# Narrow attention: order of the first groups, zero matmuls in its head, ternary weights on GpSimd, a second bank for the last quad

### What is the reference?

```python
def _L1_xattn_ref(q, k, v, Wq, bq, Wk, bk, Wv, bv, Wo, bo):      # 16 heads of 8 channels
    query, key_, value = (_split_heads(t) for t in (q @ Wq + bq, k @ Wk + bk, v @ Wv + bv))
    logits = jnp.einsum('bhqd,bhkd->bhqk', query, key_) / jnp.sqrt(8.0)
    out = jnp.einsum('bhqk,bhkd->bhqd', jax.nn.softmax(logits, axis=-1), value)
    return out.transpose(0, 2, 1, 3).reshape(B, S, H * d) @ Wo + bo

def weight_quant(w):                     # used in the feed-forward block that follows
    scale = 1.0 / jnp.clip(jnp.mean(jnp.abs(w)), 1e-05)
    return jnp.clip(jnp.round(w * scale), -1, 1) / scale
```

### Which lines change?

The quads are taken in another order: group 0 of sequences 0 and 1 first, so that the second transfer is waited for at step 4 and not at step 2. TensorE runs 7 zero matmuls behind the mean of the weights, then row scores 0 and 1, then 11 more zero matmuls ahead of row scores 2. weight_scales moves ahead of the first maxima, and the six ternary instructions move from VectorE to GpSimd, behind its last spread. The last quad's sums and transposes use bank 2, and its values are issued one iteration sooner, without the wait for the quad ahead of it.

```diff
--- before.py
+++ after.py
@@ -2531,21 +2531,27 @@
         oc_ready, oc_turned, rsum_ready, on_ready, on_turned, ont_ready = (r.sem(n) for n in (
             "oc_ready", "oc_turned", "rsum_ready", "on_ready", "on_turned", "ont_ready"))
         y_psum, y_ready, dve_steps = (r.sem(n) for n in ("y_psum", "y_ready", "dve_steps"))
-        all_ones, magnitudes, magnitude_psum, mean_taken = (r.sem(n) for n in (
-            "all_ones", "magnitudes", "magnitude_psum", "mean_taken"))
+        all_ones, magnitudes, magnitude_psum, mean_taken, wscale_ready, pool_steps = (r.sem(n) for n in (
+            "all_ones", "magnitudes", "magnitude_psum", "mean_taken", "wscale_ready", "pool_steps"))
         bank = [g.psum[:, i, :] for i in range(8)]
         q_pair, k_pair, v_pair = (g.psum[:, i:i + 2, :] for i in (2, 4, 6))
         score_pair = [q_pair, k_pair]
-        o_cols, turn_cols = bank[7][:, 0:SEQ], bank[7][:, SEQ:]
+
+        quad_bank = lambda u: bank[2] if u == QUADS - 1 else bank[7]
+        o_cols, turn_cols = lambda u: quad_bank(u)[:, 0:SEQ], lambda u: quad_bank(u)[:, SEQ:]
         row_banks = [bank[0], bank[1], bank[6]]
 
-        place = lambda n: (n // 2 // GROUPS, n // 2 % GROUPS, n % 2)
+
+        quads = [(0, 0), (1, 0)] + [(b, c) for b in range(2) for c in range(1, GROUPS)]
+        quads += [(b, c) for b in range(2, BATCH) for c in range(GROUPS)]
+        last_quad = [max(u for u in range(QUADS) if quads[u][0] == b) for b in range(BATCH)]
+        place = lambda n: quads[n // 2] + (n % 2,)
         half_of = lambda b: b // 2
         tokens = lambda b: slice(b % 2 * SEQ, b % 2 * SEQ + SEQ)
         head_rows = lambda hp, h: slice(32 * (2 * hp + h), 32 * (2 * hp + h) + TERMS)
 
-        turn_after = {2 * GROUPS * b + 2 * GROUPS + 3: b for b in range(BATCH)}
-        output_after = {2 * GROUPS * b + 2 * GROUPS + 5: b for b in range(BATCH)}
+        turn_after = {2 * last_quad[b] + 5: b for b in range(BATCH)}
+        output_after = {2 * last_quad[b] + 7: b for b in range(BATCH)}
         END = max(output_after) + 1
 
         ring = [("rows", i) for i in range(2 * 2)]
@@ -2592,6 +2598,7 @@
 
         @block.gpsimd
         def _(pool):
+            steps = Tally(pool, pool_steps)
             nc.gpsimd.memset(later.ones[:], 1.0).then_inc(all_ones, 1)
             nc.gpsimd.memset(v_heads[:, :, :, NK], 1.0).then_inc(v_ones, 1)
             nc.gpsimd.memset(v[:, TILES * NHEADS * NW:], 0.0).then_inc(v_ones, 1)
@@ -2611,8 +2618,18 @@
                                         max_col[n % 2][:].rearrange("p h q -> p (h q)").unsqueeze(2)
                                         .broadcast_to([P, 2 * QT, P]), ALU.mult).then_inc(diag_ready, 1)
 
+            def ternary(j):
+                wide, out = ((later.w1, later.w1_ternary), (later.w2, later.w2_ternary))[j]
+                steps.step(nc.gpsimd.tensor_scalar(wide[:], wide[:], later.wscale[:, j:j + 1], MAGIC, ALU.mult, ALU.add))
+                steps.step(nc.gpsimd.tensor_scalar(wide[:], wide[:], MAGIC, 1.0, ALU.subtract, ALU.min))
+                steps.add(nc.gpsimd.tensor_scalar(out[:], wide[:], -1.0, None, ALU.max))
+
             for n in range(STEPS):
                 spread_maxima(n)
+            pool.wait_ge(wscale_ready, 1)
+            for j in range(2):
+                ternary(j)
+            steps.settle()
 
         @block.tensor
         def _(pe):
@@ -2636,7 +2653,7 @@
                 b, c, hp = place(n)
                 if n % (STEPS // 2) == 0:
                     pe.wait_ge(first_terms_ready[half_of(b)], 16 * 2)
-                if n % (STEPS // 2) == 2:
+                if n in (4, STEPS // 2 + 2):
                     pe.wait_ge(terms_ready[half_of(b)], 16 * 2)
                 queries, keys, at = op[0][half_of(b)], op[1][half_of(b)], tokens(b)
                 for h in range(2):
@@ -2676,29 +2693,28 @@
                 ins.then_inc(scored, 1)
 
             def values(u):
-                b, c = u // GROUPS, u % GROUPS
+                b, c = quads[u]
                 pe.wait_ge(exp_ready, 2 * u + 2)
                 if u == 0:
-                    pe.wait_ge(mean_taken, 1)
                     pe.wait_ge(v_ones, 2)
-                else:
+                elif u < QUADS - 1:
                     pe.wait_ge(on_ready, u)
                 for kt in range(2):
                     for j in range(GH):
                         head = ((2 * b + kt) * NHEADS + GH * c + j) * NW
-                        ins = nc.tensor.matmul(o_cols[32 * j:32 * (j + 1), :], v[:, head:head + 32],
+                        ins = nc.tensor.matmul(o_cols(u)[32 * j:32 * (j + 1), :], v[:, head:head + 32],
                                                e[(2 * u + j // 2) % 4][:, j % 2, kt, :], start=(kt == 0), stop=(kt == 1))
                 ins.then_inc(pv_done, 1)
 
             def turn_quad(u):
                 pe.wait_ge(oc_ready, u + 1)
                 for qt in range(QT):
-                    ins = nc.tensor.transpose(turn_cols[:, qt * P:(qt + 1) * P], oc[u % 2][:, qt * P:(qt + 1) * P], g.ident[:])
+                    ins = nc.tensor.transpose(turn_cols(u)[:, qt * P:(qt + 1) * P], oc[u % 2][:, qt * P:(qt + 1) * P], g.ident[:])
                 ins.then_inc(oc_turned, 1)
 
             def turn_out(b):
                 wait_free(pe, ("turn", b))
-                pe.wait_ge(on_ready, GROUPS * (b + 1))
+                pe.wait_ge(on_ready, last_quad[b] + 1)
                 for i in range(QT):
                     ins = nc.tensor.transpose(ring_bank(("turn", b))[:, i * P:(i + 1) * P], on[:, QT * b + i, :], g.ident[:])
                 ins.then_inc(on_turned, 1)
@@ -2711,15 +2727,23 @@
                                            start=True, stop=True)
                 ins.then_inc(y_psum, 1)
 
+
+            pe.wait_ge(mean_taken, 1)
+            for i in range(7):
+                nc.tensor.matmul(bank[7], ones_h[:], given.zero[:], start=True, stop=True)
             row_scores(0)
             row_scores(1)
+            for i in range(11):
+                nc.tensor.matmul(bank[7], ones_h[:], given.zero[:], start=True, stop=True)
             for n in range(END):
                 if n + 2 < STEPS:
                     row_scores(n + 2)
                 if n < STEPS:
                     scores(n)
-                if n % 2 == 1 and 0 <= (n - 3) // 2 < QUADS:
+                if n % 2 == 1 and 0 <= (n - 3) // 2 < QUADS - 1:
                     values((n - 3) // 2)
+                if n == STEPS:
+                    values(QUADS - 1)
                 if n % 2 == 0 and 0 <= (n - 4) // 2 < QUADS:
                     turn_quad((n - 4) // 2)
                 if n in turn_after:
@@ -2759,7 +2783,7 @@
                 act.wait_ge(pv_done, u + 1)
                 if u >= 2:
                     act.wait_ge(oc_turned, u - 1)
-                nc.scalar.copy(oc[u % 2][:], o_cols).then_inc(oc_ready, 1)
+                nc.scalar.copy(oc[u % 2][:], o_cols(u)).then_inc(oc_ready, 1)
 
             for n in range(2 * QUADS + 3):
                 if n < STEPS:
@@ -2808,15 +2832,10 @@
                 dve.wait_ge(magnitude_psum, 1)
                 nc.vector.tensor_scalar(later.mean[:], bank[7][:, 0:2], 1.0 / (D * HID), LEAST, ALU.mult, ALU.max).then_inc(mean_taken, 1)
                 dve.wait_ge(mean_taken, 1)
-                steps.step(nc.vector.reciprocal(later.wscale[:], later.mean[:]))
+                nc.vector.reciprocal(later.wscale[:], later.mean[:]).then_inc(wscale_ready, 1)
+                dve.wait_ge(wscale_ready, 1)
                 steps.step(nc.vector.reciprocal(later.wback[:], later.wscale[:]))
                 steps.add(nc.vector.tensor_scalar(later.scaled_taps[:], later.taps[:], later.wback[:, 0:1], None, ALU.mult))
-
-            def ternary(j):
-                wide, out = ((later.w1, later.w1_ternary), (later.w2, later.w2_ternary))[j]
-                steps.step(nc.vector.tensor_scalar(wide[:], wide[:], later.wscale[:, j:j + 1], MAGIC, ALU.mult, ALU.add))
-                steps.step(nc.vector.tensor_scalar(wide[:], wide[:], MAGIC, 1.0, ALU.subtract, ALU.min))
-                steps.add(nc.vector.tensor_scalar(out[:], wide[:], -1.0, None, ALU.max))
 
             def maxima(n):
                 dve.wait_ge(rows_done, n + 1)
@@ -2827,9 +2846,9 @@
                                             AX.X, ALU.max, negate=True).then_inc(max_ready, 1)
 
             def normalise(u):
-                b, c = u // GROUPS, u % GROUPS
+                b, c = quads[u]
                 dve.wait_ge(oc_turned, u + 1)
-                o = turn_cols.rearrange("p (q j w) -> p q j w", q=QT, j=GH)
+                o = turn_cols(u).rearrange("p (q j w) -> p q j w", q=QT, j=GH)
                 nc.vector.reciprocal(rsum[u % 2][:], o[:, :, :, NK]).then_inc(rsum_ready, 1)
                 dve.wait_ge(rsum_ready, u + 1)
                 nc.vector.tensor_tensor(on[:, QT * b:QT * b + QT, c * 32:(c + 1) * 32].rearrange("p q (j d) -> p q j d", j=GH),
@@ -2855,13 +2874,10 @@
```

(5 more changed lines are left out.)

### What did one profiled run look like?

How to read it: one execution, slowest core, us unless ns; L and a number is a source line. 1 busy time by engine, 2 the same in 40 slices (tenths; PEclk the granted TensorE clock), 3 DMA queues, 4 the chain that set the end, 5 groups by cost and what they waited for, 6 DMA issues and landing times. The chain is left out here.

```text
span 754.4 us, 20125 instructions
## 1 busy us (share of the span) xinstructions
PE 650.7 (86%) x8224; PEld 466.0 (62%) x8225; DVE 573.3 (76%) x1279; ACT 468.7 (62%) x748; POOL 344.8 (46%) x325
## 2 busy tenths in 40 slices
PE   8999789999999889697789898989898987899364
PEld 3334367777767769364467787957787963455223
DVE  4897678777677657758799979389997576788587
ACT  5663577778677632474788662579854443466466
POOL 7797377657665540000599800059840003455000
PEclk9999899999999998799999999999999997799766
DMA  8565500000000000000000000000000007000000
GB/s 266 197 221 130 171 3 3 3 3 3 3 3 3 3 1 1 1 1 2 1 2 3 1 3 2 2 1 3 2 2 2 2 1 222 3 2 2 1 0 29
DMA packets 19772, 24.52 MB, mean 33 GB/s; under 512 B 4489, under 2 KB 15953, under 8 KB 19681
## 3 DMA queue, kind: packets, MB, share of 16 engines
q1 hardware_dynamic: 19248, 23.23, 9.8%
q10 hardware_dynamic: 432, 0.01, 0.0%
HBM read 20.54 MB, written 2.69 MB: 31 GB/s over the span
## 5 line engine op out<-in xcount | busy, mean ns | idle before, releaser
L702 POOL TENSOR_TENSOR probs_lo<-probs,probs_hi 128x768 f16<-128x768 f32 x62 | 101.8, 1643 | 59.7 <-ACT probs L910 54.5
L967 DVE TENSOR_REDUCE max_cols<-banks 128x2 f16<-128x768 f32 x64 | 61.5, 961 | 19.5 <-PE banks L790 18.8
L909 ACT ACTIVATE probs_hi<-banks 128x768 f16<-128x768 f32 x64 | 51.8, 810 | 26.1 <-PE banks L812 25.7
L2755 ACT ACTIVATE n_probs<-banks 128x1024 f32<-128x1024 f32 x32 | 32.7, 1023 | 33.3 <-PE banks L2673 33.3
L910 ACT ACTIVATE probs<-banks 128x768 f32<-128x768 f32 x64 | 51.5, 805 | 0.0
L2610 POOL TENSOR_TENSOR n_max_diag<-n_identity_h,n_max_cols 128x512 f16<-128x512 f16 x32 | 33.6, 1050 | 39.0 <-DVE n_max_cols L2826 35.3
L2826 DVE TENSOR_REDUCE n_max_cols<-banks 128x2 f32<-128x512 f32 x64 | 41.0, 681 | 11.5 <-PE banks L2649 11.3
L835 PE MATMUL banks<-values_hi,probs_hi 128*128 128x65 f16 x384 | 41.8, 194 | 6.4 <-DVE out_normal L984 4.4
L1772 POOL TENSOR_TENSOR g_values_lo<-g_values,g_values_hi 128x512 f16<-128x512 f32 x16 | 18.0, 1124 | 63.5 <-DVE g_values L2265 63.5
L2130 ACT ACTIVATE g_probs<-banks,g_negmax 128x256 f32<-128x256 f32 (+1 forms) x128 | 43.7, 437 | 2.7 <-DVE g_negmax L2271 2.1
L1779 POOL TENSOR_TENSOR g_diag_products<-g_probs,identity_two 128x512 f32<-128x512 f32 x32 | 40.7, 1272 | 5.5 <-ACT g_probs L2130 4.5
(11 more groups left out here) (563 smaller groups left out, 2264.4 us busy)
## 6 DMA issues: line engine op xcount, KB each, us to landing
c_wide<-ssm_c_rows SPq DMA_DIRECT2D x8, 512.0 KB, 4.2
abs_z<-ssm_c_rows SPq DMA_DIRECT2D x4, 512.0 KB, 3.9
soft_tail<-ssm_c_rows SPq DMA_DIRECT2D x4, 512.0 KB, 3.7
w_all<-in_L_ffn_w_dram SPq DMA_DIRECT2D x2, 512.0 KB
narrow_parts<-nk_parts SPq DMA_DIRECT2D x6, 128.0 KB, 2.9
narrow_parts<-nq_parts SPq DMA_DIRECT2D x6, 128.0 KB, 2.6
nk_terms<-narrow_parts SPq DMA_DIRECT2D x2, 384.0 KB, 3.9
nq_terms<-narrow_parts SPq DMA_DIRECT2D x2, 384.0 KB, 4.3
```

The costliest lines, as they stand in the source:

```text
L702: nc.gpsimd.tensor_tensor(flat(e_lo[n % 3][:]), flat(e[n % 2][:]), flat(e_hi[n % 3][:]), ALU.subtract)\
L909: nc.scalar.activation(e_hi[n % 3][:], banks_of(("unit", n))[:, :, 0:KEYS], ACT.Exp, scale=DK ** -0.5)
L967: nc.vector.tensor_reduce(max_col[n % 2][:].rearrange("p (h n) -> p h n", h=2)[:, :, 0], row_banks[:, :, 0:KEYS], AX.X, ALU.max, negate=Tr ...
```

### How long did it take before?

| what | value |
|---|---|
| median of 3 runs | 765.79 us (755.57, 765.79, 774.18) |
| profiled execution | 756.16 us, span 754.4 us, mean granted TensorE clock 0.942 |
| TensorE / VectorE / ScalarE / GpSimd busy over the whole span | 86 / 76 / 62 / 46 % |
| maxima, L2826, one of 64 | 681 ns (0.65 us in most) |
| spread of the maxima, L2610, one of 32 | 1050 ns |
| ternary weights on VectorE, L2817, L2818, L2819, for each of two matrices | 0.48, 1.15 and 0.43 us |
| mean of the weights taken (L2809) | at 637.92 us |
| product for that mean (L2633) | at 628.95 us, 0.28 us |
| 18 zero matmuls in the head (L2628) | 625.06 to 629.11 us |
| first row scores (L2649) | at 630.83 us |
| GpSimd on 128x512 float32 elsewhere: cast (L1108), product (L1779) | 610 ns, 1272 ns |
| end of the norm of narrow_attention, first instruction behind it | 709.70 us, 710.20 us |

### What happened to the run time?

The edit saved 1.1% of the run time.

The change made the kernel 1.1% faster: the ratio of its time to the time before is 0.9886, with a 95% interval of 0.9865 to 0.9906. The medians, now of 20 executions each, are 760.72 us before and 751.89 us after, so about 8.8 us are gained. One execution of before took 1514.39 us and is not in the ratio, nor are the other slow ones. The three runs that stood ahead of the prediction had a median 5 us above that of the 20.

What follows compares the result with a forecast made beforehand. The prediction took the loop to be bound by a chain around maxima, spread and scores. Its terms, 3.8 + 2.9 + 1.4 - 0.3 = 7.8 us, off a median of 765.8 gave 758 us, between 746 and 769 us.

Steps and rivals of the forecast that it cites:

- Zeros hold the clock in the first eight steps: First eight loop steps: at the full clock they should take about 14.6 us against 18.4, a gain of 3.8 us.
- Ternary weights off VectorE: Second eight loop steps: without ternary weights delaying the maxima, 18.2 us should become 15.3, a gain of 2.9 us.
- A bank for the last quad: End of the loop: the last quad's values need not wait for the quad ahead, a gain of 1.4 us.
- Eleven zeros ahead of row scores 2: Loop head: zero matmuls delay row scores 2 from 634.14 to about 635.0 us; 0.3 us charged as cost.
- Six instructions on GpSimd: Behind the last spread: ternary instructions need 3.7 to 7.6 us, about 9 us are left; cost nothing or a few tenths.
- The sum: Whole kernel: gains of 3.8, 2.9 and 1.4 us less 0.3 make 7.8 us, 1.0%.
- The strongest way to the other side: Zeros fail to keep the clock, ternary instructions over 2 us each on GpSimd: 772 us; slower by over 2%: chance 0.05.

### Why was the prediction right, and where a term was mis-sized?

**The main cause** is TensorE's clock in the first steps of the loop, and next to it the ternary weights on VectorE. Of the 9.24 us that the narrow block got shorter (88.74 to 79.50 us), 5.0 come back when the 18 zero matmuls alone are taken out of the changed kernel, and 4.3 when the ternary weights alone go back to VectorE. The second bank for the last quad is worth 1.4, and the order of the quads nothing beside the zeros. These parts add up to more than the 9.24 and so overlap; the slow stretch of the clock has no fixed length: it was 13.7 us in the kernel before, 17 us in the changed one without its zeros.

- **Zeros hold the clock in the first eight steps, 3.8 us.** The mechanism is right: with the zeros (and the weight scales that must go ahead of them) added to the kernel before, the eight steps went from 18.36 to 14.61 us, that is 3.75 us, and the granted clock stood at 1.00 (2.4 GHz) where it had been 0.50 (1.2 GHz). The size is partly luck. The 14.6 us were forecast for the whole change, and there the eight steps took 13.19 us; the 14.61 still have one group of ternary instructions in them. The forecast took 0.7 us off the later pace of 15.3 us, as no output of a sequence falls among these steps, but an output costs 1.7 us by itself: it makes two gaps between spreads 3.18 and 2.19 us long in place of 1.82.
- **Ternary weights off VectorE, 2.9 us.** Right in kind, wrong in its place, and the term where the sum missed. The forecast put both groups of three instructions in the second eight steps. The first of them stands ahead of the maxima of step 8, and so delays the gap between the spreads of steps 7 and 8, which counts into the first eight. It costs 1.4 us: with the ternary weights on VectorE and all else changed, the first eight take 14.61 us, and 13.19 without. The second eight take 16.87 and 13.92 us, which is the 2.9 us that were forecast, but it is one group, 1.4 us, and 1.55 us of longer gaps with the second drop of the clock, which the forecast had named. The whole term is 4.4 us.
- **A bank for the last quad, 1.4 us.** Right: from the last spread to the block behind, 13.58 us became 12.20. This was not taken out by itself. But the tail stays at 12.14 to 12.20 us when the zeros are taken out, or the order or the ternary weights put back, and at 13.59 us with the zeros and the earlier weight scales alone, so the new bank and the earlier values are what is left.
- **Eleven zeros ahead of row scores 2, a cost of 0.3 us.** Row scores 2 start 0.94 us later, counted from the block's start, where 0.86 were forecast. The net cost was not measured by itself, as what the full clock gives back lies in the same steps. The first spread comes 0.26 us later, but that goes with the 7 zeros: the head took 11.50 us with the 7 alone, 11.27 with the 11 alone and 11.25 before. With the 11 alone left out, row scores 2 were there 1.5 us sooner, but the clock fell, and the block was 1.2 us longer.
- **Six instructions on GpSimd, 3.7 to 7.6 us, hidden.** Hidden, but outside these bounds: they took 8.55 us, from 694.14 to 702.69 us. A cast and a product of other lines were no guide to them. The time left was mis-sized too: not 9 us, but 11.2 from the end of the last spread to the block behind, so that 2.6 us were left. The tail was 12.14 us with them on VectorE and 12.20 with them on GpSimd.
- **The sum, 7.8 us, on a median of 765.8.** It was 1.4 short of the block's 9.24 us. By stages the first eight steps gave 5.17 us and not 3.8; the later steps gave 2.95, the tail 1.38, and the head cost 0.26. The missing 1.4 us are the first ternary group. The kernel's time fell by 1.1% where 1.0% was forecast, and its 751.9 us lie inside the range of 746 to 769; the point of 758 was high mainly as it started from three runs whose median stood 5 us above that of 20.
- **The strongest way to the other side** needed zeros that do not keep the clock, and over 2 us for each ternary instruction. The clock stayed at 1.00; the costliest instruction took 1.94 us, and the three of a matrix 4.1 us together, not 6.

Ahead of the slow stretch in the kernel before, the clock fell at 632.2 us, within row scores 1, behind idle stretches of TensorE of 1.61 and 0.79 us with 0.39 us of work between them:

```profile
630.83 0.39 PE L2649 MATMUL banks<-nk_terms,nq_terms 24*128 24x256 f16 x4 [1.61 <-DMA nq_terms<-narrow_parts]
632.01 0.49 PE L2649 MATMUL banks<-nk_terms,nq_terms 24*128 24x256 f16 x4 [0.79 <-DVE n_max_cols L2826]
```

The page "TensorE: Matmul & The Clock Gate" of the Trainium skill says in its Part 1 that the same kernel runs a different number of matmuls at the lower clock from run to run. The mean granted clock of the whole changed kernel did differ among its 20 executions, from 0.937 to 0.954; how a slow stretch differs between two executions of one kernel was not seen, as the stretches of 3 to 17 us in these traces belong to different kernels.

These rows of GpSimd's timeline after carry the point on its six instructions:

```profile
694.14 0.69 POOL L2623 TENSOR_SCALAR w_cols<-w_cols,weight_scale 128x512 f32<-128x512 f32 x1
694.91 1.94 POOL L2624 TENSOR_SCALAR w_cols<-w_cols 128x512 f32<-128x512 f32 x1
696.93 1.50 POOL L2625 TENSOR_SCALAR w_ternary<-w_cols 128x512 f16<-128x512 f32 x1
```

### What carries over to other kernels?

Look at the granted clock of the first steps of a loop, not at its mean: where TensorE stands at half clock and is busy throughout, look for short idle stretches ahead of it; here matmuls on zeros in waits that existed anyway bought 3.5 to 5.0 us back. When differences of whole stretches are turned into causes, place every instruction in its stretch by its start; here one group of three stood one step further ahead than assumed, and the 1.4 us that it cost are the error of the sum. When two executions of nearly equal kernels are compared, measure the changed block from its own first instruction, as the unchanged code ahead of it differed by 4.35 us.

### What did the runs show of the hardware that was not expected?

- The length of a slow stretch of TensorE varied with small changes ahead of it: in the changed kernel about 17 us with no zeros, 6.7 us with the 7 ahead of row scores 0 alone, and 3.4 us with the 11 behind row scores 1 alone, where it began 0.4 us before the zeros and was over before they ended. With these 11 alone the block still took 80.90 us against 84.48 with none: a loop of zeros need not prevent the fall to be of use, if the slow stretch passes over it.
- GpSimd's one-input arithmetic on 128x512 float32 differed from operation to operation, and alike in both groups: multiply and add 0.69 us, subtract and minimum 1.94 us, maximum with a 16-bit result 1.50 us. The page "GPSIMD Engine Reference" of the Trainium skill, section 4.1, says that one-input operations run there roughly at line rate. The first comes near that, at 0.69 us against VectorE's 0.48 us for the same instruction; the last, at 1.50 against 0.43 us, does not, and the measurement decides.
- VectorE's subtract and minimum took 1.15 us while its neighbours of the same size took 0.48 and 0.43 us, and GpSimd's spread at that moment took 1.21 in place of 1.04 us; both were seen each time the two ran together. That they held each other up was not tested.
